# Self and cross attention as one program of sixteen batches

**Profile.** One profiled execution on the slowest core, in us unless ns is written; L12 is line 12 of the kernel. 1 busy time (PEld: TensorE's weight loads), 2 busy tenths in 40 slices (PEclk: granted clock), 3 DMA queues, 4 the chain that ended last, 5 costly groups with the idle time before them and its releaser, 6 DMA issues. The chain is left out here.

```text
span 1790.6 us, 37528 instructions
## 1 busy us (share of the span) xinstructions
PE 1530.0 (85%) x11072; PEld 1287.3 (72%) x11072; DVE 1315.2 (73%) x4126; ACT 1073.1 (60%) x3214; POOL 662.5 (37%) x600
## 2 busy tenths in 40 slices
PE   4889899975888898886399999999489889989986
PEld 4778777755767777774389999999467777767764
DVE  4889888875778887885766666665368877878886
ACT  3667676763666666674533333333278777868784
POOL 0444444440444443442100000000256565656674
PEclk9799999997899999998699999999689998989999
DMA  7222222215333333320500000000422312221220
GB/s 253 71 69 75 71 72 69 74 33 164 88 80 88 88 81 80 88 70 19 189 1 1 1 0 0 0 0 1 126 68 72 84 46 67 75 71 57 78 57 25
DMA packets 121547, 118.77 MB, mean 66 GB/s; under 512 B 26016, under 2 KB 102176, under 8 KB 121376
## 3 DMA queue, kind: packets, MB, share of 16 engines
q1 hardware_dynamic: 121376, 116.82, 23.6%
HBM read 40.19 MB, written 4.19 MB: 25 GB/s over the span
## 5 line engine op out<-in xcount | busy, mean ns | idle before, releaser
L474 POOL TENSOR_TENSOR gqa_prob<-gqa_prob,gqa_inv 128x512 f32<-128x512 f32 x256 | 271.4, 1071 | 209.5 <-DVE gqa_inv L851 208.7
L529 ACT ACTIVATE gqa_prob<-gqa_prob,gqa_neg_max 128x256 f32<-128x256 f32 x512 | 254.8, 501 | 58.0 <-DVE gqa_neg_max L860 57.2
L474 POOL TENSOR_TENSOR cross_prob<-cross_prob,cross_inv 128x512 f32<-128x512 f32 x128 | 142.6, 1114 | 244.3 <-DVE cross_inv L851 244.3
L474 POOL TENSOR_TENSOR self_prob<-self_prob,self_inv 128x512 f32<-128x512 f32 x128 | 141.7, 1107 | 216.3 <-DVE self_inv L851 216.3
L860 DVE CUSTOM_DVE_ANT_0 gqa_prob<-bank,gqa_masks 128x256 f32<-128x256 f32 x512 | 194.2, 416 | 35.0 <-PE bank L625 30.5
L1068 ACT ACTIVATE mlp_ring<-bank,mlp_b_col 128x256 f32<-128x256 f32 x128 | 60.8, 475 | 210.0 <-DVE mlp_hid_lo L1163 120.0
L529 ACT ACTIVATE self_prob<-self_prob,self_neg_max 128x256 f32<-128x256 f32 x256 | 128.2, 504 | 76.1 <-DVE self_neg_max L860 76.0
L636 PE MATMUL bank<-ident,gqa_prob 128*128 128x128 f32 x1024 | 161.1, 282 | 13.6 <-DVE gqa_prob_t L869 7.8
L625 PE MATMUL bank<-gqa_k_stack,gqa_q_stack 96*128 96x256 f32 x512 | 130.9, 339 | 39.6 <-DVE gqa_neg_max L860 32.6
L529 ACT ACTIVATE cross_prob<-cross_prob,cross_neg_max 128x256 f32<-128x256 f32 x256 | 127.9, 503 | 51.4 <-DVE cross_neg_max L860 50.8
L92 PE MATMUL bank<-mlp_xt_hi,mlp_w_hi 128*128 128x256 f32 x512 | 145.8, 285 | 8.1 <-DVE mlp_xt_lo L1197 8.1
(11 more groups left out here) (192 smaller groups left out, 4863.7 us busy)
## 6 DMA issues: line engine op xcount, KB each, us to landing
self_k_stack<-self_part_hi SPq DMA_DIRECT2D x128, 64.0 KB, 2.0
self_q_stack<-self_part_hi SPq DMA_DIRECT2D x128, 64.0 KB, 2.0
cross_q_stack<-cross_part_hi SPq DMA_DIRECT2D x128, 64.0 KB, 2.0
cross_k_stack<-cross_part_hi SPq DMA_DIRECT2D x128, 64.0 KB, 2.0
mlp_ring<-in_L_xattn_w SPq DMA_DIRECT2D x32, 256.0 KB, 4.0
gqa_q_stack<-gqa_part_hi SPq DMA_DIRECT2D x128, 64.0 KB, 2.0
x<-in_x SPq DMA_DIRECT2D x8, 512.0 KB, 7.9
self_k_stack<-self_part_lo SPq DMA_DIRECT2D x64, 64.0 KB, 2.0
```

What stands on the lines that cost most here:

```text
L474: nc.gpsimd.tensor_tensor(pr, pr, inv[:, u % PROBS, :].rearrange("p (t a) -> p t a", a=1) .broadcast_to([P, TOK, TOKENS]), ALU.mult).then_ ...
L529: ins = nc.scalar.activation(pr, pr, ACT.Exp, bias=neg_max[:, u % PROBS, h:h + 1], scale=-1.0, accum_out=sums[:, u % PROBS, h:h + 1])
```

**Old kernel.**

- time, median of 3 runs: 1788.62 us (1784.93 to 1789.7)
- profiled execution: 1792.36 us, span 1790.6 us
- busy: PE, DVE, ACT, POOL: 85%, 73%, 60%, 37%
- first mask multiplication of self: 41.60 us
- first mask multiplication of cross: 445.46 us
- aggregation of 16 tiles at the start of cross: 1.17 us on DVE
- mean granted clock of PE: 0.93

**Computes.**

```python
def attention(q, k, v, mask):
    scores = jnp.einsum('bhqd,bhkd->bhqk', q, k) / jnp.sqrt(jnp.float32(HD))     # 16 heads of 32
    scores = scores * mask - 10000.0 * (1.0 - mask)
    probs = jax.nn.softmax(scores, axis=-1)
    return jnp.einsum('bhqk,bhkd->bhqd', probs, v)
ln_out = layernorm(hidden_states, ln1_s, ln1_b)
q, k, v = jnp.split(ln_out @ w_qkv + b_qkv, 3, axis=-1)
ctx = merge_heads(attention(split_heads(q), split_heads(k), split_heads(v), ltor_mask))
x = hidden_states + ctx @ w_ao + b_ao
ln_out = layernorm(x, ln2_s, ln2_b)
q = ln_out @ w_q + b_q
k, v = jnp.split(encoder_states @ w_kv + b_kv, 2, axis=-1)
ctx = merge_heads(attention(split_heads(q), split_heads(k), split_heads(v), cross_mask))
x = x + ctx @ w_co + b_co
ln_out = layernorm(x, ln3_s, ln3_b)
x = x + gelu(ln_out @ w1 + b1) @ w2 + b2
...
```

**Modification.** Self and cross attention become one program, `attention_layers`, whose steps run over sixteen batches. The batches around the border (5 to 10) are unrolled; the last self batch projects the first cross batch, and the first cross batch does the output projection of the last self batch. The weights live in four slots; a raw weight is loaded into the place of its low part and split there. Cross weights are loaded when the self weights of their slot have been used for the last time, and split in batches 7 and 9. Statistics are aggregated per batch, with the root by GpSimd as a power of -0.5. The first loads have a new order, the first query copies are issued by GpSimd, and the value and output weights of self are split in batch 0. The tables of slots of the two layers stay as they were; MLP and grouped attention keep their programs, but for the aggregation that the MLP no longer does.

```diff
+def over_layers(eng, step):
+    n = 2 * BATCHES
+    def one(i):
+        step(batch_at(i), 0 <= i < n, i + 1 < n, i >= 1)
+    one(-1)
+    one(0)
+    with eng.Fori(0, 2) as r:
+        step(Batch(r, 1, False), True, True, True)
+        step(Batch(r, 2, False), True, True, True)
+    for i in range(5, 11):
+        one(i)
+    with eng.Fori(5, 7) as r:
+        step(Batch(r, 1, True), True, True, True)
+        step(Batch(r, 2, True), True, True, True)
+    one(n - 1)
+    one(n)
+def attention_layers(nc, ctx, shared, mem, layers, masks_in, enc):
...
+    SLOT_OF = ({"k": 0, "q": 1, "v": 2, "o": 3}, {"q": 0, "k": 1, "v": 2, "o": 3})
+    TABLES = ([("turn_x", 0, 3, 3, None), ("turn_x", 1, 4, 4, None), ("k", 0, 5, 6, 0), ("q", 0, 7, 8, 1),
+               ("k", 1, 12, 13, 0), ("q", 1, 14, 15, 1), ("v", 0, 16, 17, None), ("v", 1, 17, 18, None)],
+              [("turn_x", 0, 3, 3, None), ("turn_x", 1, 4, 4, None), ("q", 0, 5, 6, 0), ("q", 1, 6, 7, 1),
+               ("turn_enc", 0, 8, 8, None), ("turn_enc", 1, 9, 9, None), ("k", 0, 10, 11, 0),
+               ("k", 1, 14, 15, 0), ("v", 0, 16, 17, None), ("v", 1, 17, 18, None)])
+    OUT_SLOTS, OUT_AT, CTX_SLOTS = ((9, 10, 11, 12), (11, 12, 12, 13)), (4, 7), ((13, 14, 17, 21), (14, 15, 17, 21))
...
+    split_at = {(-1, -1): [], (0, 0): [("v", k) for k in range(2)], (0, 1): [("v", k) for k in range(2, KT)]}
+    for k in range(KT):
+        split_at[(0, 3 + k)] = [("o", k)]
+        split_at[(7, 1 + k)] = [("q", k)]
+        split_at[(7, 5 + k)] = [("k", k)]
+        split_at[(7, 9 + k)] = [("v", k)]
+        split_at[(9, 1 + k)] = [("o", k)]
...
+    def load_weight(sp, layer, key):
+        n = SLOT_OF[layer][key]
+        src = layers[layer]["weights"]["qkvo".index(key)]
+        if layer == 0:
+            for k in range(KT):
+                sp.dma_start(w_raw[n][:, k, :], src[k * P:(k + 1) * P, :]).then_inc(s.w_in[key][k], 16)
+        else:
+            sp.dma_start(w_raw[n][:, :, :], src.rearrange("(k p) n -> p k n", p=P)).then_inc(s.w_in[key][0], 16)
...
+        def stacks(u, p):
+            passed(sp, s.proj_free, nth_use(p, NP, plan(p).index[u] + 1), s.sp_passed)
+            passed(sp, s.scores_done, nth(before(p), NU, (u[1] + 1) * HALF), s.sp_passed)
+            stack(sp, u, p)
+        def step(b, attend, project, finish):
+            if not project:
+                return
+            p = after(b)
+            if not attend:
+                load_x(0)
+                load_weight(sp, 0, "k")
+                load_x(1)
+                for layer in range(2):
+                    for dst, i in ((q_bias, 0), (k_bias, 1)):
+                        sp.dma_start(dst[:, layer, :], layers[layer]["biases"][i].rearrange("(j p) -> p j", p=P),
+                                     allow_slow_non_contiguous=True).then_inc(s.col_bias_in, 16)
+                load_weight(sp, 0, "q")
+                load_mask(p)
+                sp.dma_start(v_bias[:, :], row_of(layers[0]["biases"][2], D)).then_inc(s.v_bias_in, 16)
+                sp.dma_start(o_bias[:, :], row_of(layers[0]["biases"][3], D)).then_inc(s.o_bias_in, 16)
+                load_weight(sp, 0, "v")
+                load_weight(sp, 0, "o")
+                sp.wait_ge(s.proj_free, plan(p).index[("k", 0)] + 1)
+                stack(sp, ("k", 0), p)
+                sp.wait_ge(s.proj_free, plan(p).index[("k", 1)] + 1)
+                stack(sp, ("k", 1), p)
+                for n in range(2, BATCHES):
+                    load_x(n)
+                return
+            if is_at(b, FIRST - 2):
+                sp.wait_ge(s.normed, TOK * FIRST)
+                sp.dma_start(n_scale[:, :], row_of(layers[1]["norm"][0], D)).then_inc(s.norm_in, 16)
+                sp.dma_start(n_bias[:, :], row_of(layers[1]["norm"][1], D)).then_inc(s.norm_in, 16)
+            if is_at(b, FIRST):
+                sp.wait_ge(s.x_biased, TOK * FIRST)
+                sp.dma_start(o_bias[:, :], row_of(layers[1]["biases"][3], D)).then_inc(s.o_bias_in, 16)
+            if is_at(b, FIRST - 1):
+                sp.wait_ge(s.proj_free, NP[0] * FIRST)
+                load_weight(sp, 1, "v")
+                sp.dma_start(v_bias[:, :], row_of(layers[1]["biases"][2], D)).then_inc(s.v_bias_in, 16)
+            if p.cross:
+                if not is_at(b, FIRST - 1):
+                    passed(sp, s.maxed, nth(b, NU, 0), s.sp_passed)
+                load_mask(p)
+                for t in range(TOK):
+                    load_enc(p, t)
+            for u in plan(p).order:
+                if is_at(b, FIRST) and u == ("k", 1):
+                    sp.wait_ge(s.out_done, TOK * FIRST)
+                    load_weight(sp, 1, "o")
+                if is_at(b, FIRST - 2) and u == ("q", 1):
+                    sp.wait_ge(s.proj_free, nth_use(p, NP, plan(p).index[("k", 1)] + 1))
+                    load_weight(sp, 1, "q")
+                    sp.wait_ge(s.proj_free, nth_use(p, NP, plan(p).index[("q", 1)] + 1))
+                    load_weight(sp, 1, "k")
+                stacks(u, p)
+        over_layers(sp, step)
...
+        def batch_root(b):
+            passed(pool, s.var_in, nth(b, 1, 4), s.pool_passed)
+            nc.gpsimd.tensor_tensor(column(rstd, in_layer(b, TOK), TOK), var[:, 0:TOK], exponent[:, 0:TOK],
+                                    ALU.pow).then_inc(s.rstd_in, 1)
...
+            if not attend and project:
+                inverse_root(0, TOK, 1)
+                pool.wait_ge(s.col_bias_in, 64)
+                nc.gpsimd.tensor_scalar(q_bias[:, :, :], q_bias[:, :, :], QS, None, ALU.mult).then_inc(s.neg_bias, 1)
+                inverse_root(TOK, TOK, 2)
+                for m in range(2):
+                    pool.wait_ge(s.proj_free, plan(after(b)).index[("q", m)] + 1)
+                    stack(pool, ("q", m), after(b))
+            for t in range(NU if attend else SUM_LAG):
+                for u, ub in unit_at(t, SUM_LAG, b, attend, finish):
+                    pool.wait_ge(s.inv_done, nth(ub, NU, u + 1))
+                    pr = prob[:, u % PROBS, :, :]
+                    nc.gpsimd.tensor_tensor(pr, pr, inv[:, u % PROBS, :].rearrange("p (t a) -> p t a", a=1)
+                                            .broadcast_to([P, TOK, TOKENS]), ALU.mult).then_inc(s.prob_done, 1)
+                if t == 8:
+                    bias_x(b)
+                if is_at(b, 0) and t == 10:
+                    inverse_root(2 * TOK, TILES - 2 * TOK, 3)
+            if finish:
+                batch_root(before(b))
+        over_layers(pool, step)
...
+        def split_low(layer, key, k):
+            n = SLOT_OF[layer][key]
+            dve.wait_ge(s.w_high, split_count(layer, key, k))
+            nc.vector.scalar_tensor_tensor(out=w_lo[n][:, k, :], in0=w_raw[n][:, k, :],
+                                           scalar=QS if key == "q" else 1.0, in1=w_hi[n][:, k, :].bitcast(F32),
+                                           op0=ALU.mult, op1=ALU.subtract).then_inc(s.w_split, 1)
...
+        def batch_moments(b):
+            wait(dve, s.rstd_in, nth(b, 1, 3))
+            for t in range(TOK):
+                dve.wait_ge(s.stats_done, nth(b, TOK, t + 1))
+                dve.sem_inc(s.dve_passed, 1)
+                nc.vector.bn_aggr(moments[:, t, :], stats[:, t, :]).then_inc(s.moments_in, 1)
+            dve.wait_ge(s.moments_in, nth(b, TOK, TILES + TOK))
+            dve.sem_inc(s.dve_passed, 1)
+            found = moments[:, 0:TOK, 0]
+            nc.vector.tensor_tensor(column(mean, in_layer(b, TOK), TOK), found, found, ALU.max)
+            nc.vector.tensor_scalar(var[:, 0:TOK], moments[:, 0:TOK, 1], EPS, None, ALU.add).then_inc(s.var_in, 1)
...
+        def step(b, attend, project, finish):
+            if not attend and project:
+                p = after(b)
+                dve.wait_ge(s.x_first, 16)
+                first_stats(0, TOK)
+                first_moments(0, TOK, 1)
+                for t in range(TOK):
+                    normalise(t, p)
+                for t in range(TOK):
+                    finish_normalise(t, p)
+                for k in range(KT):
+                    split_low(0, "k", k)
+                for j in range(NP[0]):
+                    if j == TOK:
+                        for k in range(KT):
+                            split_low(0, "q", k)
+                        dve.wait_ge(s.neg_bias, 1)
+                    if plan(p).left_at[j] < NU:
+                        low(j, p)
+                    if j == TOK:
+                        dve.wait_ge(s.x_second, 16)
+                        first_stats(TOK, 2 * TOK)
+                        first_moments(TOK, 2 * TOK, 2)
+                offsets(p)
+                return
...
+                for layer, key, k in splits(t, b):
+                    split_low(layer, key, k)
+            if finish and attend:
+                batch_moments(before(b))
...
-        aggregate(nc, shared, 1e-5).then_inc(s.stats_in, 1)
-        dve.wait_ge(s.std_in, 1)
```

(118 more changed lines are left out.)

486 lines of the change are left out of this document (added).

**After the run.** New time over old: 0.997, so close to no change.

The changed kernel takes 1783.49 us (median; 1780.88 to 1788.92), the kernel before, timed beside it, 1789.1 us: a ratio of 0.997, 95% interval 0.9957 to 0.9983. It is faster by 5.6 us, where 27 us were forecast, and lies 6.5 us above the upper end of the range, 1777 us.

A forecast was written before the change was run, and what follows sets the result against it. TensorE sets the pace in both attention stages, VectorE close behind, but neither at the border between them. Sum: 51 - 14 - 4 - 3 - 1 + 4 - 5 - 1 = 27 us gained: 1762 us, range 1744 to 1777.

The forecast's parts named there:

- the failed step: Cross weight splits in running batches: twelve in the last self batch cost 4 us, four later ones 1 us.
- The start: Before the first mask: it comes 8 us earlier; value and output splits and the late x take back 4.
- the statistics: Aggregation per batch and its waits: 0.4 us in each of 14 batches, 5 us lost, and 1 at the end.
- the border: Between self and cross: running batches through removes about 51 us; projections moved into the last self batch cost 14.
- the first cross batch: First batch of cross attention: carrying an output projection costs 3 us.
- The end: Statistics at the end of the attention stages: 1 us lost.
- The way to the other side: Splits and weight loads wait in order in queues; with statistics and copies, 16 batches lengthen 3.5 us each: 1794 us; slower 0.04.

**Why the forecast had the sign and missed the size.**

**The main cause.** The gain was forecast at 27 us and came out at 5.6, because the weights of cross were split inside running batches at a price of 27.0 us: with the loads and splits of cross left out, the kernel took 1756.5 us instead of 1783.5. The forecast had set 5 us for it, from the 0.62 us that one split keeps VectorE busy and the room that VectorE had. That is the failed step. It priced the work and not the place in the queue: in the last self batch each slot became a loop over two engines (mask, exponentials, high part, low part, next mask) of 3.94 us, where a steady slot has 3.0. With the query load ahead of the key copies and the output splits four slots later, so that ScalarE waits for no landing (5.2 us in batch 7, 7.6 us in batch 9), the kernel took 1772.9 us. With ScalarE's half also one slot ahead of VectorE's, it took 1760.8 us, with every split still done. By the times, waiting therefore cost 22.7 us and all else about the splits 4.3. By the traces of the two batches, 7 and 9, it was 18.1 and 8.4 us (123.4 us together as changed, 105.3 with the high parts earlier, 96.9 without the splits). The 5 us that had been set lie within these 4 to 8, which are what the work alone cost at most. The start missed by another 6.7 us and the statistics by 3; the border and the first cross batch came out 2 us better each.

**The border.** Taking the hole away was to bring 51 us, less 14 for the projections that move into the last self batch. Without the cross splits the way from the first mask of that batch to the first mask of cross took 48.9 us, against 88.1 us before: 39.2 us gained, forecast 37. This step was right. As changed, it took 65.2 us.

**The first cross batch.** It was charged 3 us for the output projection that it takes over; it took 48.3 us instead of 47.2, so 1.1.

**The statistics per batch.** Charged with 6 us, from the two aggregations and an allowance for waits (0.4 us in 14 batches, which is 5.6 and was entered as 5, and 1 at the end). With the aggregation left out the kernel took 1774.5 us, 9.0 us less; the six middle self batches fell from 269.2 to 258.3 us. The mechanism was right, the size too small: the four short operations stand between two masks and held the second one up by 1.21 us, not 0.4. At the end of batches 8 and 9 the same operations took 0.57 us: there the one for the means found GpSimd idle and took 0.16 us, while in the six self batches it took 0.47 to 0.85 us and ended 0.01 us after a multiplication on GpSimd. Why the six batches gained 1.8 us each, more than the 1.21, stays open.

**The start.** Forecast as 8 us earlier, a figure that was worked out from no row, and 4 given back in batch 0. The first mask came 4.35 us earlier and batch 0 took 7.0 us longer: a loss of 2.7 us in place of a gain of 4. The first mask waits for the second key part, which VectorE got at 35.94 us after an idle of 8.39 us: it takes the place of the first key part, whose twelve copies were still being issued at 32.9 us; ScalarE waited 8.43 us for the last of them to land, and the order of the loads had little hold on that. Batch 0 paid for the value and output splits: with these put into that idle time, batch 0 fell from 60.9 to 57.1 us and the kernel took 1779.3 us. There the wait for the late x rose from 1.2 to 6.6 us, which would account for the rest; no run moved the loads of x.

**The end.** 1 us was charged; from the last mask of cross to the MLP's first normalisation it took 28.7 us instead of 25.2. Of the 3.55 us, 1.5 lie between the end of the last statistics and that normalisation (8.8 us instead of 7.3), where the last aggregation and root now stand ahead of the barrier; the rest was not looked into. The last masks of cross came 1.8 us sooner after the first of their batch, so the end as a whole cost 1.8 us.

**The way to the other side** that the forecast named, splits and loads that wait in order in the queues, is what happened, in two batches instead of sixteen. It was written down and given almost no weight: the slots of the splits and the places of the loads stood in the diff, and the slot loop mask, exponentials, high part, low part, next mask could be read from the kernel's code.

**What to carry to other kernels.**

Work put into a running pipeline is priced by what its wait holds up, not by its own duration: look at what each engine does next in its queue, and whether the thing waited for is ready by then. A pair of operations on two engines belongs in different slots, the first half a slot earlier; delaying the second half instead may only hand the wait to the consumer, as it did to TensorE in batch 7 (60.4 to 60.1 us). In batch 9 the delay did help, from 52.5 to 49.1 us; it seems to depend on how soon the consumer needs the second half, which no run varied. Before moving set-up work out of a first step, look for idle time there: eight splits fitted into 8.4 us of it for nothing.

**What was not expected of the hardware.**

A megabyte of weights took 5.1 to 8.6 us from its issue to its landing, two to three slots of 3 us; the longest was the second of two issued 0.4 us apart, beside the copies of query and key parts.

VectorE's split of 128 by 512 comes every 0.62 us where four follow each other. In the kernel with the high parts a slot earlier it took 0.67 to 0.69 us 25 times and 0.84 to 1.61 us seven times. All seven stand in batches 7 and 9, where they add 4.0 us to VectorE's time. Each of the seven began while GpSimd was in an operation and ended 0.55 us after it, as here, at 390.08 and 389.53 us:

```profile
388.49 1.04 POOL L503 TENSOR_TENSOR prob<-prob,inv 128x512 f32<-128x512 f32 x1 [2.27 <-DVE inv L843]
388.65 1.43 DVE L736 SCALAR_TENSOR_TENSOR w_lo<-w_raw,w_hi 128x512 fp32r<-128x512 f32 x1
```
The mask multiplication, which reads one input from a `bank`, where TensorE writes, took 0.67 to 0.69 us also in the 120 cases in which it began inside such an operation. So what a split costs depends on what GpSimd does at that moment; no run moved GpSimd's operations to try it.
